# Who applies the third norm's last chunk, when the ternary weights are computed, and the order of the products of spectra

**Profiler page.** One profiled execution on the slowest core, in us unless ns is written; L12 is line 12 of the kernel. 1 busy time (PEld: TensorE's weight loads), 2 busy tenths in 40 slices (PEclk: granted clock), 3 DMA queues, 4 the chain that ended last, 5 costly groups with the idle time before them and its releaser, 6 DMA issues.

```text
span 489.3 us, 7368 instructions
## 1 busy us (share of the span) xinstructions
PE 448.5 (92%) x2539; PEld 323.6 (66%) x2539; DVE 313.2 (64%) x844; ACT 216.2 (44%) x428; POOL 199.3 (41%) x236
## 2 busy tenths in 40 slices
PE   7778899899999999999999999889889989999892
PEld 5447578667787676666666679568456646767672
DVE  1788815289989863333333216889696979977685
ACT  2324642696535356333333223001773963563435
POOL 3696498101108592000000003476760326875524
PEclk9999999999999999999999999989899999999998
DMA  6940000400000000222222000000000000000002
GB/s 127 287 90 1 2 1 1 125 2 1 1 1 1 1 0 1 63 63 62 62 63 62 2 0 1 1 0 3 0 1 0 1 1 0 2 0 2 1 0 86
DMA packets 24812, 13.70 MB, mean 28 GB/s; under 512 B 7100, under 2 KB 24392, under 8 KB 24776
## 3 DMA queue, kind: packets, MB, share of 16 engines
q1 hardware_dynamic: 24776, 13.24, 10.3%
HBM read 12.18 MB, written 1.05 MB: 27 GB/s over the span
## 4 chain that ended last, share of the span: by engine, by line
PE 66%; DVE 15%; POOL 6%; ACT 6%; issue 5%; POOLq 0%; ACTq 0%; DVEq 0%
PE ps L1966 7%; PE ps L1928 5%; PE ps L1970 5%; PE ps L1901 4%; PE ps L1806 3%; DVE arena_b L1487 3%; PE ps L1767 3%; PE ps L1760 3%; PE ps L2015 3%; PE ps L1824 3%; PE ps L1814 3%; PE ps L1644 2%; PE ps L2166 2%; PE ps L1679 2%; DVE bn L1187 2%
## 5 line engine op out<-in xcount | busy, mean ns | idle before, releaser
L604 POOL TENSOR_SCALAR rstd<-mv 128x4 f32<-128x4 f32 x32 | 7.9, 246 | 199.9 <-issue 106.4
L1388 DVE TENSOR_TENSOR arena_a<-ps,arena_b 128x320 f32<-128x320 f32 (+1 forms) x64 | 31.4, 491 | 67.9 <-PE ps L1970 53.5
L960 ACT ACTIVATE arena_b<-ps 128x320 f32<-128x320 f32 (+1 forms) x64 | 27.9, 436 | 58.9 <-PE ps L1966 58.9
L1966 PE MATMUL ps<-arena_b,arena_a 128*128 128x320 f32 x128 | 46.4, 444 | 2.0 <-DVE arena_a L1388 1.0
L1195 DVE TENSOR_SCALAR x_tok<-x_tok,mv,rstd 128x128 f32<-128x128 f32 x76 | 29.2, 446 | 13.2 <-POOL rstd L607 12.5
L607 POOL TENSOR_TENSOR rstd<-rstd,mhalf 128x4 f32<-128x4 f32 x32 | 34.8, 1089 | 2.7
L1966 PEld LDWEIGHTS ps<-arena_b,arena_a 128*128 128x128 f32 x128 | 22.8, 189 | 16.7 <-issue 8.1
L1185 DVE TENSOR_TENSOR x_tok<-ps,x_tok 128x512 f32<-128x512 f32 x20 | 13.7, 683 | 31.4 <-PE ps L1767 15.1
L1970 PE MATMUL ps<-arena_b,arena_a 128*128 128x320 f32 x96 | 33.7, 432 | 0.0
L1290 DVE SCALAR_TENSOR_TENSOR arena_a<-arena_a 128x128 f32<-128x128 f32 x126 | 33.4, 347 | 0.0
L1187 DVE BATCH_NORM_STATS2 bn<-x_tok 128x6 f32<-128x128 f32 x128 | 27.9, 281 | 1.1
(11 more groups left out here) (289 smaller groups left out, 1083.7 us busy)
## 6 DMA issues: line engine op xcount, KB each, us to landing
arena_a<-in_L_ffn_w SPq DMA_DIRECT2D x16, 192.0 KB, 2.8
arena_a<-in_L_ffn_w SPq DMA_DIRECT2D x8, 224.0 KB, 2.4
x_tok<-in_L_attn_x SPq DMA_DIRECT2D x4, 256.0 KB, 6.7
arena_a<-in_L_ffn_w SPq DMA_DIRECT2D x32, 32.0 KB, 2.5
out<-x_tok SPq DMA_DIRECT2D x4, 256.0 KB, 2.3
arena_a<-in_L_ffn_w SPq DMA_DIRECT2D x2, 256.0 KB, 6.6
arena_a<-in_L_attn_W_q SPq DMA_DIRECT2D x1, 512.0 KB, 5.2
arena_a<-in_L_attn_W_k SPq DMA_DIRECT2D x1, 512.0 KB, 6.6
```

Of the source, the lines that this page charges most:

```text
L960: a.activation(esil[dst, n % 2, :], ps[src, 4 + n % 2, 0:HALF_SLOTS], ACT.Silu).then_inc(s_sil, 1)
L1388: v.tensor_tensor(eh[r, e % 2, j, HALF_SLOTS * hb:HALF_SLOTS * (hb + 1)], ps[r, (6 if full else 4) + m % 2, 0:HALF_SLOTS], esil[r, m % 2, ...
L1966: te.matmul(ps[:, 4 + n % 2, 0:HALF_SLOTS], ew13[e % 2][:, at:at + P], rhs, start=True, stop=True).then_inc(s_eh1, 1)
```

**Starting point.**

| | before |
|---|---|
| median of 3 | 489.07 us |
| profiled execution | 491.02 us |
| span of the profile | 489.3 us |
| TensorE busy | 448.5 us (92%) |
| VectorE busy | 313.2 us (64%) |
| ScalarE busy | 216.2 us (44%) |
| GpSimd busy | 199.3 us (41%) |
| TensorE's granted clock, 312 to 324 us | 0.86 |

**Reference program.**

```python
x = layernorm(x + L1_ffn(x))                 # norm with index 3
# L2_attn
u = x @ Win.T + bin_
u_f, k_f = rfft(u, n=512), rfft(k, n=512)    # along the sequence
y = irfft(u_f * k_f)[..., :256] + u * Dp
x = layernorm(x + y @ Wout.T + bout)         # norm with index 4
# L2_ffn
xn = (x - mean(x)) * rsqrt(var(x) + 1e-3) * ln_gamma + ln_beta
beta = mean(abs(weight))
w_q = clip(round(weight / (beta + 1e-5)), -1, 1)
gamma = max(abs(xn))
xq = clip(xn * 128 / gamma, -128 + 1e-5, 128 - 1e-5)
x = layernorm(x + (xq @ w_q) * gamma * beta / 128)
```

**Change tried.** The last chunk of norm 3 is applied by ScalarE, in all four tiles, between its evictions of transposed chunks 2 and 3, and no longer by VectorE; for it GpSimd also computes the offset (nmr). The sum over the weights moves from between norm chunks into the last expert's work on VectorE, its matmul to the start of the combining, and the ternary weights ahead of the norm. TensorE waits for them at batch 6 of the combining and no longer at the second half's inverse transforms. The bias addition of chunk 2 (u_out(2)) comes ahead of product (0, 3).

```diff
--- before.py
+++ after.py
@@ -416,7 +416,7 @@
 
         def by_scalar_engine(layer, c):
 
-            return layer in BURST and not (layer == 5 and c >= 2)
+            return layer in BURST and not (layer == 5 and c >= 2) or (layer == 3 and c == 3)
 
         HT = NT // 2
 
@@ -789,8 +789,8 @@
                 act.wait_ge(s_tp, NC * level + c + 1)
                 a.activation(xT[:, CHUNK * c:CHUNK * (c + 1)], ps[:, c, :], ACT.Copy).then_inc(s_xT, 1)
 
-            def normalise(dst, scale, offset, c, signal):
-                last = c == NC - 1
+            def normalise(dst, scale, offset, c, signal, shared=True):
+                last = c == NC - 1 and shared
                 for i in range(CT * c, CT * (c + 1) - (2 if last else 0)):
                     ins = a.activation(dst[:, i, :], x_tok[:, i, :], ACT.Identity, bias=offset[:, i:i + 1],
                                        scale=scale[:, i:i + 1])
@@ -798,7 +798,7 @@
 
             def ln_apply(layer, c):
                 act.wait_ge(s_rstd, rstd_at(layer, c) + 2)
-                normalise(x_tok, rstd, nmr, c, s_xtok)
+                normalise(x_tok, rstd, nmr, c, s_xtok, shared=layer in BURST)
 
             weights_out(0)
             xT_out(0, 0)
@@ -971,8 +971,9 @@
                 if b in (4, 6):
                     xT_out(4, b // 2 - 2)
 
-            for c in (2, 3):
-                xT_out(4, c)
+            xT_out(4, 2)
+            ln_apply(3, 3)
+            xT_out(4, 3)
             def yT2_out(c):
                 act.wait_ge(s_y, c + 1)
                 a.activation(yT[:, CHUNK * c:CHUNK * (c + 1)], ps[:, c, :], ACT.Copy).then_inc(s_yT, 1)
@@ -1375,9 +1376,12 @@
             positions(1)
             for t in range(HT, NT):
                 dispatch(t)
+            dve.wait_ge(s_hd, 80)
             for m in range(EXPERTS * 2 * NFB):
                 e, u = divmod(m, 2 * NFB)
                 hb = u % 2
+                if e == EXPERTS - 1 and u == 0:
+                    v.tensor_reduce(cols[:, 24:25], bw, AX.X, ALU.add, apply_absolute_value=True).then_inc(s_bsum, 1)
                 j, full = expert_block(u), u >= 2
                 if full:
                     dve.wait_ge(s_eh3, 2 * (NFB - 1) * e + u - 1)
@@ -1403,11 +1407,18 @@
                                 kf[:, km:km + 2, :].unsqueeze(2).broadcast_to([P, 2, 4, P]),
                                 ALU.mult).then_inc(s_prod, 1)
 
-            dve.wait_ge(s_hd, 80)
+            beta, thr, nthr = cols[:, 34:35], cols[:, 35:36], cols[:, 37:38]
+            dve.wait_ge(s_bws, 1)
+            link(v.tensor_scalar(beta, ps[:, 3, 0:1], 1.0 / (P * P), None, ALU.mult))
+            link(v.tensor_scalar(thr, beta, 1e-5, 0.5, ALU.add, ALU.mult))
+            link(v.tensor_scalar(nthr, thr, -1.0, None, ALU.mult))
+            link(v.tensor_scalar(bwt, bw, nthr, None, ALU.is_lt))
+            v.scalar_tensor_tensor(out=bwq, in0=bw, scalar=thr, in1=bwt, op0=ALU.is_gt,
+                                   op1=ALU.subtract).then_inc(s_bwq, 1)
+
             ln_stats(3, 0)
             ln_apply(3, 0)
             ln_stats(3, 1)
-            v.tensor_reduce(cols[:, 24:25], bw, AX.X, ALU.add, apply_absolute_value=True).then_inc(s_bsum, 1)
             ln_apply(3, 1)
             u_out(0)
             ln_stats(3, 2)
@@ -1417,9 +1428,8 @@
             spectra_product(0, 1)
             ln_stats(3, 3)
             spectra_product(0, 2)
-            ln_apply(3, 3)
+            u_out(2)
             spectra_product(0, 3)
-            u_out(2)
             spectra_product(0, 4)
             u_out(3)
             spectra_product(0, 5)
@@ -1435,21 +1445,8 @@
                 return v.tensor_reduce(cols[:, 25 + c:26 + c], xnT[:, CHUNK * c:CHUNK * (c + 1)], AX.X, ALU.max,
                                        apply_absolute_value=True)
 
-            beta, thr, nthr = cols[:, 34:35], cols[:, 35:36], cols[:, 37:38]
             least, most = cols[:, 32:33], cols[:, 33:34]
 
-            def ternary_weights():
-
-                dve.wait_ge(s_bws, 1)
-                link(v.tensor_scalar(beta, ps[:, 3, 0:1], 1.0 / (P * P), None, ALU.mult))
-                link(v.tensor_scalar(thr, beta, 1e-5, 0.5, ALU.add, ALU.mult))
-                link(v.tensor_scalar(nthr, thr, -1.0, None, ALU.mult))
-                link(v.tensor_scalar(bwt, bw, nthr, None, ALU.is_lt))
-                v.scalar_tensor_tensor(out=bwq, in0=bw, scalar=thr, in1=bwt, op0=ALU.is_gt,
-                                       op1=ALU.subtract).then_inc(s_bwq, 1)
-
-
-            ternary_weights()
             ln_stats(4, 0, 2 * NC + 1)
             ln_stats(4, 1, 2 * NC + 2)
             bit_norm(0)
@@ -2004,11 +2001,14 @@
                 mm.then_inc(s_uf, 1)
 
             out_transpose(0)
+            pe.wait_ge(s_bsum, 1)
+            te.matmul(ps[:, 3, 0:1], ones[:], cols[:, 24:25], start=True, stop=True).then_inc(s_bws, 1)
             for b in range(BATCH):
                 if b + 1 < BATCH:
                     out_transpose(b + 1)
                 if b == 6:
                     u_in(1)
+                    pe.wait_ge(s_bwq, 1)
                 pe.wait_ge(s_eo, b + 1)
                 for t in (2 * b, 2 * b + 1):
                     for k in range(ST):
@@ -2035,15 +2035,10 @@
             u_in(3)
             transform(1, 0)
             transform(1, 1)
-            pe.wait_ge(s_bsum, 1)
-            pe.wait_ge(s_us, NC)
-            te.matmul(ps[:, 3, 0:1], ones[:], cols[:, 24:25], start=True, stop=True).then_inc(s_bws, 1)
             for hb in range(2):
                 pe.wait_ge(s_yf, 3 * hb + 1)
                 if hb == 0:
                     pe.wait_ge(s_prod, 4)
-                if hb:
-                    pe.wait_ge(s_bwq, 1)
                 for c in (2 * hb, 2 * hb + 1):
                     for i in range(2):
                         for m in range(2):
```

**Estimate beforehand.** The prediction took a chain of waits through VectorE, then TensorE, to bound the stretch. 1.0 + 0.6 + 1.2 - 0.1 = 2.7 us turns 489.07 into 486.4 us, between 484.7 and 488.3 us.

**After the run.** Faster: a run takes 0.72% less time than it did.

The median is 485.71 us (19 runs) against 489.8 us for the kernel before (19 runs beside them). The ratio of the times is 0.9928, with a 95% interval of 0.9913 to 0.9943: of 489.8 us, 3.5 us less (2.8 to 4.3). The two medians alone differ by 4.1 us, which that interval holds; the text goes by the ratio.

The account below looks back on a forecast made before the run.

Parts of the forecast that it names:

- The last chunk, 1.0 us earlier: Third norm's last chunk: ScalarE, idle then, should start at about 316.1 and end at 317.8 instead of 318.8, 1.0 us.
- The clock, 0.6 us: Between 318.8 and 322.7: TensorE's shorter idle time may keep its clock up, worth up to 1.2 us, half counted.
- The ternary weights, 1.2 us: Second half's inverse transforms: TensorE's wait of 1.18 us for the ternary weights is gone, and GpSimd's sums don't replace it.
- The matmul moved into the combining, a loss of 0.1 us: Moved work falls where VectorE idles for 12 us; one small matmul costs TensorE about 0.1 us.
- The way to a slower kernel, 490.7 us: Bias additions and sums queue behind longer scale-and-offset work, TensorE waits for them, its clock drops; chance of slower 0.07.
- The products' order: VectorE's products before the projection's bias addition (322.74) fit in the time left, so their order costs nothing.

**Why the prediction was right, and where it was not.**

**Main cause.** The change gains 3.5 us (2.8 to 4.3) because two pieces of VectorE's work, each made longer by waiting for GpSimd's sums, no longer lie on the path. With the ternary weights early alone the kernel gained 2.3 us (1.2 to 3.4), and with the last chunk on ScalarE alone 1.6 us (0.3 to 2.8); together 3.9 us, which agrees with the whole. The chunk took 3.13 us on VectorE beside a sum of 2.34 us, and 1.11 us on the same engine when GpSimd's sum was held back until it was done; that one wait gained 2.2 us (1.2 to 3.1) by itself. The comparison for the ternary weights took 2.40 us beside a sum and 0.29 us with GpSimd idle. For the ternary weights no run removes that waiting alone, so its share is an estimate from rows: without those 2.11 us VectorE would have been free at about 333.5 us. The first chunk's addition for norm 4 could have begun no earlier than 333.8 us (1.16 us behind the output projection that started at 332.60), and TensorE would have reached the second half's inverse transforms at 334.4 us. So the waiting by itself would explain the whole of that delay.

**The last chunk, 1.0 us earlier: right.** The transposes start 1.08 us earlier relative to the chunk's addition (5.64 us behind it instead of 6.72) in the kernel after, and 1.09 us with this part alone. ScalarE does it in 1.65 us beside the sums.

**The clock, 0.6 us: not given by this part.** The prediction took half of the 1.2 us that a full clock would be worth between the transposes and the bias addition. In the kernel after the distance from the transposes to the bias addition is 3.73 us against 3.92, so 0.2 us less, and with the chunk on ScalarE alone 4.12 us, 0.2 us more. The idle time fell only to 1.94 us and the clock still dropped, a little later. The full 1.2 us appeared where the idle time was 1.01 us: with GpSimd's sum held back the distance is 2.73 us. So the size of the full effect was right; the change got 0.2 us of it where 0.6 us were counted.

**The ternary weights, 1.2 us: the time moved, the step failed.** The prediction took TensorE's wait of 1.18 us before the second half's inverse transforms as the price. With that wait alone removed, and VectorE's work left behind the last product, the kernel took the same time (ratio 1.0003, 0.9978 to 1.0027). VectorE, let go at 335.56 us, came out of its work on the second chunk just as the third chunk's addition began at 342.50, so it held a second path of the same length. The prediction took 1.2 us for the wait alone and nothing for VectorE's delay. The change removes both. From the first half's inverse transforms to that third chunk it gains 1.61 us, in the kernel after and with this part alone: 1.35 us between the first half's output projection and the second half's inverse transforms (3.19 us before, 1.84 us after), where the wait was, 0.18 us from there to the third chunk's addition (6.71 and 6.53 us), where VectorE had been the later one, and 0.08 us ahead of both.

**The matmul moved into the combining, a loss of 0.1 us: not seen.** From the start of the last expert's closing matmuls (279.33 us before, 278.11 after) to the last chunk's addition for norm 3 it is 32.77 us in both kernels. At its old place the matmul stood between the transforms and the first half's inverse transforms. The distance from the last chunk's bias addition to those inverse transforms is 4.40 to 4.42 us in the three kernels that have it there and 4.28 to 4.29 us after the change and with only TensorE's wait removed (with the ternary weights early alone the lower clock hides it). So moving it gained about 0.1 us.

**The way to a slower kernel, 490.7 us: it did not come about.** It had GpSimd's sums end no earlier and TensorE wait for them in place of the ternary weights. The sums ended at 332.70 us instead of 335.18, and TensorE has no wait before or within the second half's inverse transforms.

**The products' order: right.** VectorE waits 3.41 us for TensorE before the bias addition they stand ahead of, so their order costs nothing.

**The sum.** The terms make 2.7 us and the kernels' ratio 3.5 us. By rows, 3.72 us of the difference lie between the last chunk's addition and the ternary layer: 1.27 us up to the bias addition, 0.13 us to the inverse transforms, 1.61 us to the third chunk, and 0.71 us to the ternary layer, which the prediction didn't have. In that last part the granted clock was 0.88 in the profile before and 1.00 in the one after (14.5 us from the third chunk on). It was 0.88 too with the last chunk on ScalarE alone and with only TensorE's wait removed, and 1.00 with the ternary weights early alone and with GpSimd's sum held back. The last of these has the ternary weights where they were, so their place alone doesn't decide it. Nor does idle time alone: behind idle times of 1.53 and 0.47 us, 4 transposes there took 1.11 us before, and behind 1.53 and 0.48 us they took 0.66 us with GpSimd's sum held back. With one profile of each kernel, what does stays open. So that the total came within 1 us of the forecast is in part luck: the clock gave 0.4 us less than was counted, the ternary weights 0.4 us more and partly by another path, and these 0.7 us lay where the prediction had not looked.

**What to carry to other kernels.**

When an instruction is several times as long as the same form elsewhere and ends with a long GpSimd instruction, price the wait, and ask whether the GpSimd work can come later: one wait on GpSimd gained 2.2 us here, and needed no work to move. When a late piece of work holds two engines, the wait shown on one of them is not its price; look also at what the engine that does the work is late for. The granted clock moved single stretches by 0.7 to 2 us from one profile to another here, so the spans of two profiles can't price a term of that size. Distances between fixed points of the stage can, where the granted clock beside them is the same in both.

**What the runs showed of the hardware.**

Two forms of VectorE instructions on tiles of 128x128 in SBUF (TENSOR_SCALAR, which applies the norm and does the comparison, and SCALAR_TENSOR_TENSOR) ran one at a time with GpSimd's sums of two tiles in SBUF. In the kernel with only TensorE's wait removed, three sums of 2.33 us each began at 326.92, so they ended at about 331.6 and 333.9. The comparison ran in 0.28 us around the first of these ends, and the next instruction, which reads two tiles, ran from 331.72 to 334.06, to the end of the third sum: 2.34 us instead of the 0.35 us that it takes with GpSimd idle. The products, which read PSUM and SBUF, kept 1.2 us each beside the same sums (6 in 6.88 us after the change). The statistics of the norm, which read one tile in SBUF, kept 0.87 us for four beside a sum, as with GpSimd idle. ScalarE kept 1.65 us. The Trainium skill, page "SBUF — State Buffer", section "SBUF: two separate sides", says that VectorE and GpSimd share a pair of ports which one instruction takes for its whole length while the other one blocks, and that VectorE takes it in its two-port modes or with two inputs in SBUF. The traces agree, with 3.13 against 1.11 us, 2.40 against 0.29 us, and 2.34 against 0.35 us.

I had not expected TensorE's clock to drop after so little idle time. Before the last chunk's transposes it kept its full clock with 1.01 us of idle time and fell with 1.94 us, as with 3.02 us. Further on it fell in one kernel and not in another behind the same idle times of 1.5 and 0.5 us, so the length of the gap alone does not decide it. The clock's two levels can be seen in one form: 8 matmuls of 128x512 took 3.70 us in the kernel after and 5.64 us in the kernel with the ternary weights early alone, partly at the low level. The Trainium skill, page "TensorE: Matmul & The Clock Gate", section "Part 1: The HAM clock gate", gives these levels as 1.2 and 2.4 GHz. The traces come near that ratio of 2: 4 transposes in 1.12 against 0.60 us and 2 fillers in 1.91 against 1.02 us are both 1.9.
